# Two short attentions with scores in banks of their own, one batch element ahead, and an opening that reads its turned tokens first

**Profiler page.** One profiled execution on the slowest core, in us unless ns is written; L12 is line 12 of the kernel. 1 busy time (PEld: TensorE's weight loads), 2 busy tenths in 40 slices (PEclk: granted clock), 3 DMA queues, 4 the chain that ended last, 5 costly groups with the idle time before them and its releaser, 6 DMA issues.

```text
span 1720.8 us, 26618 instructions
## 1 busy us (share of the span) xinstructions
PE 1557.9 (91%) x10356; PEld 1099.2 (64%) x10356; DVE 641.7 (37%) x1128; ACT 528.0 (31%) x1070; POOL 210.7 (12%) x360
## 2 busy tenths in 40 slices
PE   5999999999999999988988799999999877856798
PEld 3877677757676777644476467777776444434686
DVE  5244634454345444444775300000000235145333
ACT  3144533453344434452323011111111134133111
POOL 5111511132012311100030000000000012012000
PEclk9999999999999999999989799999999887877699
DMA  5151301130013111141004347787775100100064
GB/s 205 30 172 53 97 20 25 26 125 21 23 26 99 45 24 26 26 197 56 1 0 196 141 145 274 296 305 261 299 273 216 57 1 1 74 1 1 34 234 179
DMA packets 43084, 184.06 MB, mean 107 GB/s; under 512 B 7528, under 2 KB 7656, under 8 KB 27632
## 3 DMA queue, kind: packets, MB, share of 16 engines
q1 hardware_dynamic: 42352, 180.62, 29.3%
q0 software_dynamic: 640, 2.10, 0.3%
HBM read 156.47 MB, written 9.44 MB: 96 GB/s over the span
## 4 chain that ended last, share of the span: by engine, by line
PE 84%; DVE 7%; ACT 3%; issue 2%; SPq 1%; DMA 1%; POOL 0%; DVEq 0%; ACTq 0%
PE ps L1728 9%; PE ps L1738 9%; PE ps L1445 8%; PE ps L1517 7%; PE ps L1471 7%; PE ps L1472 7%; PE ps L1473 7%; PE ps L1437 6%; PE ps L1508 5%; PE ps L1528 4%; PE ps L1719 3%; PE ps L1866 2%; ACT probs L724 1%; PE ps L1873 1%; PE ps L1429 1%
## 5 line engine op out<-in xcount | busy, mean ns | idle before, releaser
L1024 DVE TENSOR_REDUCE negmax<-ps 128x1 f32<-128x1024 f32 x128 | 151.2, 1220 | 71.0 <-PE ps L1508 70.9
L1728 PEld LDWEIGHTS ps<-arena,w1q 128*128 128x128 f32 x1408 | 162.3, 192 | 16.1 <-issue 16.1
L1728 PE MATMUL ps<-arena,w1q 128*128 128x128 f32 x1408 | 162.6, 275 | 0.0
L1517 PEld LDWEIGHTS ps<-ident,probs 128*128 128x128 f32 x1024 | 110.7, 143 | 75.2 <-issue 74.8
L1738 PE MATMUL ps<-arena 128*128 128x512 f32 x352 | 158.3, 592 | 0.0
L1517 PE MATMUL ps<-ident,probs 128*128 128x128 f32 x1024 | 156.9, 287 | 0.1
L1471 PE MATMUL ps<-w_hi,ctx_hi 128*128 128x256 f32 x512 | 149.4, 292 | 6.9 <-DVE V L1016 6.1
L1032 DVE COPY probsT<-ps 128x512 f32<-128x512 f32 x128 | 87.9, 687 | 175.3 <-PE ps L1517 174.9
L724 ACT ACTIVATE probs<-ps,negmax 128x1024 f32<-128x1024 f32 x128 | 141.6, 1114 | 18.5 <-PE ps L1517 18.5
L1473 PE MATMUL ps<-w_hi,ctx_lo 128*128 128x256 f32 x512 | 144.8, 283 | 0.0
L1472 PE MATMUL ps<-w_lo,ctx_hi 128*128 128x256 f32 x512 | 144.8, 283 | 0.0
(11 more groups left out here) (244 smaller groups left out, 2345.9 us busy)
## 6 DMA issues: line engine op xcount, KB each, us to landing
w1q<-in_w SPq DMA_DIRECT2D x44, 1026.0 KB, 5.5
arena<-in_w SPq DMA_DIRECT2D x44, 1024.0 KB, 7.6
ctx_raw<-in_ctxT SPq DMA_DIRECT2D x16, 1024.0 KB, 4.9
K_rows<-K_tile SPq DMA_DIRECT2D x256, 64.0 KB, 2.0
tokens_at<-zeros SPq DMA_DIRECT2D x24, 256.0 KB, 3.1
arena<-tokens_at SPq DMA_DIRECT2D x22, 256.0 KB, 3.4
arena<-in_wg SPq DMA_DIRECT2D x11, 512.0 KB, 3.6
arena<-in_wu SPq DMA_DIRECT2D x11, 512.0 KB, 4.4
```

The lines of the kernel that those rows point to most:

```text
L1024: ins = dve.tensor_reduce(negmax[:, i % 2, 1 + c:2 + c], ps[:, 2 * c:2 * c + 2], AX.XY, ALU.max)
L1517: ins = pe.transpose(ps[:, 4 + q % 2, (c % 4) * P:(c % 4 + 1) * P], probs[:, c * P:(c + 1) * P], ident[:])
L1728: ins = pe.matmul(ps[:, q % 2, m * P:(m + 1) * P], w1q[q][:, k * FQ + m * P:k * FQ + (m + 1) * P], xg[:, k], start=(k == 0), stop=(k == KD ...
```

**Old kernel.**

| | before |
|---|---|
| median of 3 runs | 1722.25 us (1719.45 to 1731.81) |
| the profiled execution | 1722.56 us, span 1720.8 us |
| TensorE busy | 1557.9 us (91%) |
| VectorE, ScalarE, GpSimd busy | 641.7, 528.0, 210.7 us |
| chain that ended last, by engine | PE 84%; DVE 7%; ACT 3% |

**Task.**

```python
x = x + L0_xattn(layernorm(x), ctx)      # 128 queries, 2048 keys: the opening is its query product
x = x + L0_attn(layernorm(x))
x = x + L0_ffn(layernorm(x))
x = x + L1_xattn(layernorm(x), ctx)      # "3" in the kernel
x = x + L1_attn(layernorm(x))            # "4" in the kernel
x = x + L1_ffn(layernorm(x))

def L1_xattn(q_in, ctx):
    logits = heads(q_in @ w_q + b_q) @ heads(ctx @ w_k + b_k).T
    attn = softmax(logits - triu(ones) * 1e12)
    return (attn @ heads(ctx @ w_v + b_v)) @ w_out + b_out

def L1_attn(x):
    probs = softmax(heads(x @ Wq + bq) @ heads(x @ Wk + bk).T / sqrt(32))
    intervened = probs with column 0 set to 0
    intervened = intervened / max(sum(intervened), 1e-9)
    combined = probs + 0.5 * (intervened - probs)
    return (combined @ heads(x @ Wv + bv)) @ Wo + bo
```

**Modification.** In the opening, x is loaded in four parts and the query weights come right behind it; ScalarE reads the turned tokens before it rounds the weights; half of the first context sums move behind two of the query reads; and TensorE waits for the last query read only before the second context block. In the two short attentions, scores take banks 0 to 3 (group r bank r) with a semaphore of their own for ScalarE's reads, all else goes around banks 4 to 7; the first scores are issued after one value product of four; scores of element b+1 stand before the turns of element b; an output follows one element behind; the turned groups 1 and 3 are read by VectorE; the maxima are negated by the reduction itself. `Tiles` now looks up the last result in the same bank.

```diff
     def wait_free(self, pe, key):
-        n = self.number[key] - self.banks
-        if n >= 0:
-            old = self.keys[n]
+        old = self.before[key]
+        if old is not None:
             pe.wait_ge(self.read[self.reader[old]], self.count[old])
...
         def small_plan(st):
-            p = turn_plan("n" + st) + [(("q" + st, m), "dve") for m in range(G)]
-            p += [(("k" + st, m), "act") for m in range(G)] + [(("v" + st, b), "dve") for b in range(B)]
+            p = turn_plan("n" + st) + [(("q" + st, m), "dve", m) for m in range(G)]
+            p += [(("k" + st, m), "act") for m in range(G)] + [(("v" + st, 0), "dve")]
+            p += [(("s" + st, 0, r), "exp", r) for r in range(4)]
+            p += [(("v" + st, b), "dve") for b in range(1, B)]
...
+            for b in range(B):
+                if b + 1 < B:
+                    p += [(("s" + st, b + 1, r), "exp", r) for r in range(4)]
+                o = [(("o" + st, b - 1), "dve")] if b else []
+                t = [(("t" + st, b, r), ("act", "dve")[r % 2]) for r in range(4)]
+                p += (o + t if outputs_first(st) else t + o) + [(("pv" + st, b), "act")]
+            return p + [(("o" + st, B - 1), "dve")]
...
-            sp.dma_start(X[:], a["x"].rearrange("b p d -> p b d")).then_inc(x_loaded, 16)
+            for b in range(B):
+                sp.dma_start(X[:, b], a["x"][b]).then_inc(x_loaded[b], 16)
+            sp.dma_start(wq0[:], a["wq0"]).then_inc(w0_loaded, 16)
             sp.dma_start(cols[:], a["cols"]).then_inc(consts_loaded, 16)
             sp.dma_start(bv0[:], a["bv0"]).then_inc(consts_loaded, 16)
-            sp.dma_start(wq0[:], a["wq0"]).then_inc(w0_loaded, 16)
...
             std(0)
+            turn_read(tiles1, "n0", xnT0)
             act.wait_ge(w_loaded, 16)
             for n in range(2):
                 act.activation(w_hi[:, n], w_raw[:, n], ACT.Copy).then_inc(w_hi_made, 1)
-            turn_read(tiles1, "n0", xnT0)
...
 # ScalarE, small_attention
-                for r in range(4):
-                    exps(0, r)
-                for b in range(B):
-                    if b + 1 < B:
-                        for r in range(4):
-                            exps(b + 1, r)
-                    for r in range(4):
-                        turned_read(b, r)
+                for b in range(B):
+                    if b:
+                        values_read(b - 1)
+                    following = range(4) if b + 1 < B else range(0)
+                    if outputs_first(st):
+                        for r in following:
+                            exps(b + 1, r)
+                        turned_read(b, 0)
+                        turned_read(b, 2)
+                    else:
+                        turned_read(b, 0)
+                        for r in following[:1]:
+                            exps(b + 1, r)
+                        turned_read(b, 2)
+                        for r in following[1:]:
+                            exps(b + 1, r)
+                values_read(B - 1)
...
 # VectorE, opening
-            for n in range(2 * NZB):
+            for n in range(NZB):
                 context_sum(0, n)
             for m in range(G):
+                if m == G // 2:
+                    for n in range(NZB, 2 * NZB):
+                        context_sum(0, n)
                 tiles1.wait_ready(dve, ("q0", m))
...
 # VectorE, small_attention
-                    step(dve.tensor_reduce(row_max[:, 0, n % 4], S4(ps[:, tiles3.bank(("s" + st, b, r))]), AX.X, ALU.max))
-                    dve.tensor_scalar(row_max[:, 1, n % 4], row_max[:, 0, n % 4], -1.0, None, ALU.mult)\
-                       .then_inc(sm_max, 1)
+                    dve.tensor_reduce(row_max[:, r], S4(ps[:, tiles3.bank(("s" + st, b, r))]), AX.X, ALU.max,
+                                      negate=True).then_inc(sm_max, 1)
+
+                def turned_read(b, r):
+                    tiles3.wait_ready(dve, ("t" + st, b, r))
+                    dve.tensor_copy(prT[:, r], ps[:, tiles3.bank(("t" + st, b, r))]).then_inc(tiles3.read["dve"], 1)
+
+                def output_added(b):
+                    tiles3.wait_ready(dve, ("o" + st, b))
+                    dve.tensor_tensor(X[:, b], ps[:, tiles3.bank(("o" + st, b))], X[:, b], ALU.add)\
+                       .then_inc(tiles3.read["dve"], 1)
...
                 for b in range(B):
                     for r in range(4):
-                        if b + 1 < B:
+                        score_sum(b, r)
+                    following = range(4) if b + 1 < B else range(0)
+                    if outputs_first(st):
+                        factors(b)
+                        for r in following:
                             score_max(b + 1, r)
-                        score_sum(b, r)
-                    if st == "4":
-                        factors(b)
-                add_output(tiles3, "o" + st, obias)
+                        if b:
+                            output_added(b - 1)
+                        turned_read(b, 1)
+                        turned_read(b, 3)
+                    else:
+                        for r in following[:1]:
+                            score_max(b + 1, r)
+                        turned_read(b, 1)
+                        for r in following[1:2]:
+                            score_max(b + 1, r)
+                        turned_read(b, 3)
+                        for r in following[2:]:
+                            score_max(b + 1, r)
+                        if b:
+                            output_added(b - 1)
+                for b in range(B):
+                    if b == B - 1:
+                        output_added(b)
+                    tiles3.wait_read(dve, ("o" + st, b))
+                    ins = dve.bn_stats(stats[:, b], X[:, b])
+                step(ins)
...
 # TensorE
-            tiles1.wait_read(pe, ("q0", G - 1))
...
             for j in range(NZB):
+                if j == 1:
+                    tiles1.wait_read(pe, ("q0", G - 1))
                 pe.wait_ge(ctx_split, 2 * j + 2)
...
                 scores(0)
-                scores(1)
+                for b in range(1, B):
+                    by_token(tiles3, ("v" + st, b), kvT, b, wv, 0, D)
+                if st == "3":
...
                 for b in range(B):
+                    if b + 1 < B:
+                        scores(b + 1)
+                    if b and outputs_first(st):
+                        output(b - 1)
                     turns(b)
+                    if b and not outputs_first(st):
+                        output(b - 1)
                     values(b)
-                    if b + 2 < B:
-                        scores(b + 2)
-                    if b >= B - 2:
-                        output(2 * (b + 2 - B))
-                        output(2 * (b + 2 - B) + 1)
+                output(B - 1)
```

More of the change, by code:

```diff
@@ L66, in __init__ @@
     def __init__(self, sems, plan, banks=8):
[L67 to L71, removed]
+        self.ready, self.read = sems[0], dict(zip(("act", "dve", "exp"), sems[1:]))
+        self.number, self.reader, self.count, self.at, self.before = {}, {}, {}, {}, {}
+        done = {name: 0 for name in self.read}
+        last = {}
+        for n, (key, reader, *at) in enumerate(plan):
             assert key not in self.number
@@ L74, in __init__ @@
             self.number[key], self.reader[key], self.count[key] = n, reader, done[reader]
-        self.keys = [k for k, _ in plan]
+            self.at[key] = at[0] if at else n % banks
+            self.before[key] = last.get(self.at[key])
+            last[self.at[key]] = key
         self.total = done
     def bank(self, key):
-        return self.number[key] % self.banks
+        return self.at[key]
     def wait_free(self, pe, key):
-        n = self.number[key] - self.banks
-        if n >= 0:
-            old = self.keys[n]
+        old = self.before[key]
+        if old is not None:
             pe.wait_ge(self.read[self.reader[old]], self.count[old])
@@ L138, in build @@
         rinv = sb("rinv", [P, 4, H])
-        row_max = sb("row_max", [P, 2, 4, 4])
+        row_max = sb("row_max", [P, 4, 4])
         sums = sb("sums", [P, 2, 3, H])
@@ L263, in build @@
         consts_loaded = sem("consts_loaded")
-        x_loaded = sem("x_loaded")
+        x_loaded = [sem(f"x_loaded{b}") for b in range(B)]
         w0_loaded = sem("w0_loaded")
@@ L272, in build @@
         s2 = [sem("s2_ready"), sem("s2_act"), sem("s2_dve")]
-        s3 = [sem("s3_ready"), sem("s3_act"), sem("s3_dve")]
+        s3 = [sem("s3_ready"), sem("s3_act"), sem("s3_dve"), sem("s3_exp")]
         ctx_loaded = [sem(f"ctx_loaded{j}") for j in range(NZB)]
@@ L385, in build, with outputs_first, upper_banks @@
         tiles2 = Tiles(s2, plan2)
+        def outputs_first(st):
+            return st == "4"
         def small_plan(st):
-            p = turn_plan("n" + st) + [(("q" + st, m), "dve") for m in range(G)]
```

(101 more changed lines are left out.)

**Forecast.** Outside its short stages the kernel was taken as bound by TensorE, which waits in three stretches. Opening 7, first attention 20 and second 21 make 48 us off 1722, so 1674 us, range 1660 to 1692.

**Outcome.** Change in run time: -3.6%.

| | before | after |
|---|---|---|
| median, first comparison | 1725.55 us | 1661.93 us, ratio 0.9637 (0.9604 to 0.9670) |
| median, second comparison, another chip | 1722.59 us | 1668.80 us, ratio 0.9675 (0.9638 to 0.9711) |
| span of the profiled execution | 1720.8 us | 1666.9 us |
| TensorE busy | 91% | 93% |

The account below looks back on a forecast made before the run.

Parts of the forecast that it names:

- the maxima run under scaling and turning: Short attentions: with next scores in their own banks, their maxima and exponentials run under scaling and turning; estimated 11.5 us an element.
- row of waits: Second attention: maxima, exponentials, sums, factors, scaling, turning and reading run one after the other, 17.9 us from turn to turn.
- The opening: Before the key products: token reads first and x in four loads start query products near 14; with last-read wait, 7 us.
- The two attentions: Both short attentions: overlapping work of neighbouring elements saves about 20 us in the first and about 21 in the second.
- the three steps: Second attention, from element to element: 11.5 us an element instead of 17.9, saving some 15 us with the last step shorter.
- VectorE's floor: Second attention: VectorE's least time per element, about 41/4 = 10.3 us, from its 41.28 us busy.
- the first softmax under the value products: Second attention's start: the first softmax runs under the last three of four value products, saving some 4 us.
- the tail: End of the second attention: a shorter tail saves 2 us.
- Half of the turned reads on VectorE: Short attentions: half of the turned reads move to VectorE, whose negation of the maxima goes away; no size of its own.
- TensorE's clock: A busier TensorE should keep more of its granted clock, 0.73 in the second attention before; no gain sized.
- The strongest way to the other side: VectorE's fixed order waits for outputs and turned reads: 19 us an element, late split context, 1735 us; no separate chance given.

**Why the prediction was right, and what it undersized.**

**The cause.** The kernel went from about 1724 to 1662 us (1669 on another chip), 54 to 64 us where 48 were forecast, mainly because VectorE now takes the sums and factors of an element before the maxima of the next. Before, VectorE stood idle for 8.8 to 10.0 us in each of four steps, with the exponentials that it was to sum already there, until the next element's scores came, and these stood behind the values of the element before. These four steps, each from the turns of one element to those of the next, took between 16.4 and 17.9 us and now take between 7.6 and 10.2, which is 30.7 of the 48.8 us that the two attentions gained. No run put this one order back, so the wait is read from the two traces. The other edits are ruled out for these steps: banks of the scores' own and shared reads changed nothing when they were undone, the early first scores act mostly on the start, and output products did not stand in these steps before. The negation inside the maximum, 0.17 us an instruction as a separate one, was not tried alone.

The prediction had this in half a sentence, that the maxima run under scaling and turning, and expected it from banks of the scores' own; with one ring of eight banks the stretches were 66.3 and 64.0 us, as with the split. Its row of waits also held the exponentials, which did not stand in the chain between the elements, and left out the values and scores, which did. The scores must come early, though: issued behind the values of the element before, with all else of the change kept, they made the stretches 77.9 and 87.4 us and the whole 1708.7.

**The opening** was sized at 7 us. One trace shows the first key product 8.5 us earlier, the first scores came 6.3 to 9.0 us earlier in twelve traces, and the opening alone on the kernel before took 1715.9 us against 1723.7. The reason given, that ScalarE rounds the weights before it reads the turned tokens, was only part of it: with those two alone swapped the key products came 2.9 us earlier, since VectorE made 9.0 us of context sums before it read the queries.

**The two attentions** were sized at 20 and 21 us and gave 24.5 and 24.3. In the second the three steps were to save some 15 us and saved 15.6, but by two misses that cancel: the element was estimated at 11.5 us and measured 10.2, and the last step of the kernel before was 10.6 us, where 15 us of saving at 11.5 us an element needs some 14. With 11.5 us and the last step as measured the saving would have been 11.7; that the 15 came out is luck. The 10.3 us called VectorE's floor was none: it is a quarter of all that VectorE did in the stretch, with bias additions (5.0 us) and statistics outside the elements. The terms that were too small are the start up to the turns of element 0, 4 us for 5.5 (the first softmax under the value products), and the tail behind the turns of element 3, 2 us for 3.2.

**The first softmax under the value products** was sized at 4 us for the second attention. With all value products put back ahead of the scores it grew by 3.4 us and the first by 5.2, where the starts, up to the turns of element 0, had gained 5.5 and 6.3.

**Half of the turned reads on VectorE** was listed among the savings. With all reads back on ScalarE the stretches were 63.6 and 64.0 us: it is worth nothing here. Nor are the banks of the scores' own: with one ring of eight and the same order they were 66.3 and 64.0, and the changed kernel itself showed 66.0 and 64.0 in a second trace.

**TensorE's clock** was expected to hold better, without a number. The granted clock rose from 0.77 to 0.95 of full speed in both stretches, a mean of its two levels, 1.2 and 2.4 GHz, while TensorE's idle time in them fell from 21.6 and 34.5 us to 7.7 and 15.2. The Trainium skill's page "TensorE: Matmul & The Clock Gate", section "What's actually happening", says that the throttled state is the default and that activity releases it; the trace agrees in that the clock rose where the idle time fell.

**The strongest way to the other side**, VectorE's fixed order of work making elements wait for outputs, was there but small: in the first attention the output product and its addition did stand in the chain, and adding the output behind the next sums took 64.3 to 61.2 us in one run. It cost about 3 us, not the gain.

**What bounds the attentions now.** In the second, two loops of nearly one length: VectorE's sums and factors with GpSimd's scaling, and a longer one, seen when the first was cut, through VectorE's sums, ScalarE's exponentials and reads and TensorE's products, 20.2 us for two elements. GpSimd scaling only a quarter of the columns left the stretch at 64.3 us, all turned reads on ScalarE at 64.0, and all sums accumulated on ScalarE at 63.2; three edits at once (half of the sums accumulated on ScalarE, the reads split so that the next sums wait for no late group, and shorter factors) brought it to 60.1. How far the lower clock in some of these runs (0.87 to 0.91 instead of 0.95) hid part of a gain stays open.

**Why the whole is less sharp than its parts.** Stages that the change does not touch vary: the long attention took 700.8 to 713.7 us in the traces. That is enough to let two comparisons give 64 and 54 us for one change, but no run shows that it did, nor what sets it.

**What to carry to other kernels.**

Where no engine is full and the chain hands each tile through all of them, look in the trace for an engine that stands idle although the input of a later operation in its program is ready: here VectorE did so for 9.97 us, with a maximum of the next element ahead of this element's sums. Put the operation that is ready first, and issue the next tile's first steps early on the engines that feed it; check by experiment whether extra buffers, or work moved between engines, add anything to that order. The Trainium skill's page "Perfetto Trace Analysis", section "Matmul Optimizations", asks for all eight PSUM banks to be in use; here one ring of eight and a split into four and four both use all eight and gave the same time in the second attention, so the split added nothing to the order. A step of 4 us in the chain is worth 4 us only if no second loop of the same length stands behind it: shorten it in one run before moving work, and then shorten both.

**What the runs showed of the hardware.**

An exponential with an accumulated sum is two instructions on ScalarE: beside each 128x128 ACTIVATE stands an ACTIVATION_READ_ACCUMULATOR (mean 244 ns, overlapping its neighbours), and 16 of them took 5.70 instead of 4.25 us. The same state space block took 224.4 us in the profile of before and 229.1 in that of after, at granted clocks of 0.87 and 0.85, with no instruction of it changed; in the changed kernel's second trace it took 224.4 us at 0.87 again, so this is a spread of executions and not the change. VectorE kept to the order of its program: it stood idle for 9.97 us before a maximum whose scores were late, while the exponentials for the sum behind it had been there for 11.3 us.
